# Expert tree of a graph layer: a ring of 37 weight pairs instead of 34, another order of the levels, and output tiles summed and sent one by one around the last level

### What is the reference?

```python
        for _ in range(DEPTH + 1):
            all_nodes.append(current)
            score = jnp.einsum('td,td->t', flat_x, w1s[current]) + b1s[current]
            all_logits.append(score)
            choice = ((jnp.sign(score) + 1.0) / 2.0).astype(jnp.int32)
            current = current * 2 + choice + 1
        ...
        for i in range(DEPTH + 1):
            nodes_i = all_nodes[i]
            t_i = jnp.einsum('td,tdo->to', flat_x, w2s[nodes_i]) + b2s[nodes_i]
            out = out + t_i * path_weights[:, i][:, None]
        return out.reshape(B, S, OUTPUT_WIDTH)
```

### Which lines change?

Four things change.

1. The ring has 37 slots (`RING` counts matrices, 74). Its three new slots lie over columns that held other tiles of the tree stage, so `xs`, `gwT`, `lhs2`, `sel` and `first` move 3072 columns up, and `reg` grows by 3072 columns (12288 bytes of each partition).
2. The levels come in the order 6, 3, 2, 4, 7, 5, 1. Level 1 has two nodes, both fixed, so its nine moving products only serve spilling nodes: unit k writes window k + 1, which is now written into the code (`at_w`).
3. The ten bias units move: three stand in levels 6, 3 and 4, five in level 2, and the last two at (7, 68) and (5, 20). The stores of `acc` become four: tiles 0 to 3 after the bias unit (4, 12), rows 0 to 63 of tile 4 after (7, 68), the rest after (5, 20).
4. The sums of the output tiles are done tile by tile, four instructions of 64 x 128 each (`tile_out`). Tile j waits only for its own two windows (`used` at unit 2j of level 1) and for all of GpSimd's additions. Tile 0's sums stand in VectorE's program between the masks of the last but one and of the last unit. Each indirect DMA waits for its own tile's four sums.

```diff
-RING = 68
+RING = 74
-ORDER = (6, 3, 1, 4, 7, 2, 5)
+ORDER = (6, 3, 2, 4, 7, 5, 1)
+END = ORDER[-1]
-B2_AT = tuple([(1, k) for k in range(2, 9)] + [(2, k) for k in range(4, 7)])
+B2_AT = ((6, 36), (3, 8), (2, 4), (2, 5), (2, 6), (2, 7), (2, 8), (4, 12), (7, 68), (5, 20))
-        reg = sb("reg", [128, 25768 + 14232])
+        reg = sb("reg", [128, 25768 + 17304])
...
-            e.wait_ge(added, UP[B2_AT[-1]] + 1)
+            e.wait_ge(added, UP[B2_AT[2 * NT - 3]] + 1)
             e.dma_start(out[0:4 * TP, :].rearrange("(t p) d -> p t d", p=TP), acc[:, 0:NT - 1, :]).then_inc(s_acc, 16)
-            e.dma_start(out[4 * TP:4 * TP + 112, :], acc[0:112, NT - 1, :]).then_inc(s_acc, 16)
+            e.wait_ge(added, UP[B2_AT[2 * NT - 2]] + 1)
+            e.dma_start(out[4 * TP:4 * TP + WIN, :], acc[0:WIN, NT - 1, :]).then_inc(s_acc, 16)
+            e.wait_ge(added, UP[B2_AT[2 * NT - 1]] + 1)
+            e.dma_start(out[4 * TP + WIN:4 * TP + 112, :], acc[WIN:112, NT - 1, :]).then_inc(s_acc, 16)
             e.dma_start(out[4 * TP + 112:N, :], acc[112:LAST, NT - 1, :]).then_inc(s_acc, 16)
-            e.wait_ge(s_acc, 48)
+            e.wait_ge(s_acc, 64)
...
-                e.wait_ge(os_ready, 4 * (j // 2 + 1))
+                e.wait_ge(os_ready, 4 * (j + 1))
...
+            def tile_out(j):
+
+                e.wait_ge(used, BASE[END] + 2 * j + 1)
+                e.wait_ge(added, len(UPPER))
+                for h in range(2):
+                    for q in range(2):
+                        cols_q = slice(q * D // 2, (q + 1) * D // 2)
+                        e.tensor_tensor(os_[h * WIN:(h + 1) * WIN, j, cols_q], moved[:, j, h, cols_q],
+                                        fixed[q * WIN:(q + 1) * WIN, j, h, :], ALU.add).then_inc(os_ready, 1)
...
-            e.wait_ge(used, U)
-            e.wait_ge(added, len(UPPER))
...
+                    if l == END and k == 7:
+                        tile_out(0)
+            for j in range(1, NT):
+                tile_out(j)
...
-                    at_w = within(at[u % RU] & 4095, (NW - 1) * D)
+                    at_w = (k + 1) * D if l == END else within(at[u % RU] & 4095, (NW - 1) * D)
...
-    nc = _bacc.Bacc("TRN2", target_bir_lowering=False, num_devices=1)
+    nc = _bacc.Bacc("TRN2", target_bir_lowering=False, num_devices=1, dynamic_dma_scratch_size=4096)
```

More of the change, by code:

```diff
@@ L287, in graph_layer @@
         starts = part16(reg_q, 5160, 128, BF16, R)
-        sel = part16(reg_q, 13080, 3 * LEVELS, BF16, LEVELS, 128)
-        first = part(reg_q, 13592, 1, U)
-        gwT = part(reg_q, 10520, 128, 2, R)
+        sel = part16(reg_q, 16152, 3 * LEVELS, BF16, LEVELS, 128)
+        first = part(reg_q, 16664, 1, U)
+        gwT = part(reg_q, 13592, 128, 2, R)
         xsT = part(reg_w, 1280, 128, 2, R)
@@ L301, in graph_layer @@
         nrow = reg_w[:, 0:2 * R].bitcast(I32)
-        xs = [part(reg_q, at, 128, 2, R) for at in (11800, 9048)]
+        xs = [part(reg_q, at, 128, 2, R) for at in (14872, 12120)]
         lhs = part(reg_w, 4672, 128, NLHS, 2, WIN)
-        lhs2 = part(reg_q, 13592, 128, NLHS, 2, WIN)
+        lhs2 = part(reg_q, 16664, 128, NLHS, 2, WIN)
         consts = w_root[:, 0, :]
@@ L1454, in masked @@
                                               op1=ALU.mult)
+            moved = ps_flat[0:WIN, 0:2 * NT * D].rearrange("p (j h d) -> p j h d", j=NT, h=2)
+            fixed = acc2.rearrange("p (j h d) -> p j h d", j=NT, h=2)
+            def tile_out(j):
[6 more added lines that the diff above has]
+                                        fixed[q * WIN:(q + 1) * WIN, j, h, :], ALU.add).then_inc(os_ready, 1)
             e.wait_ge(s_sort, 4)
```

### Where does the old version spend its time?

One profiled execution on the slowest core, in us unless ns is written; L12 is line 12 of the kernel. 1 busy time (PEld: TensorE's weight loads), 2 busy tenths in 40 slices (PEclk: granted clock), 3 DMA queues, 4 the chain that ended last, 5 costly groups with the idle time before them and its releaser, 6 DMA issues.

```text
span 342.3 us, 9235 instructions
## 1 busy us (share of the span) xinstructions
PE 315.8 (92%) x2685; PEld 227.6 (67%) x2691; DVE 235.3 (69%) x681; ACT 161.9 (47%) x497; POOL 127.9 (37%) x249
## 2 busy tenths in 40 slices
PE   7998999999999999798999999999999997999910
PEld 2577879998878887574556666666666663667900
DVE  3846969964466447769889877798776664677650
ACT  2455765531261634392436664354666653535600
POOL 6400001004030405263036665655555553454555
PEclk9999999999999999899999999999999999999975
DMA  6981413829999200005375999999999999997015
GB/s 173 301 164 31 136 47 102 191 81 318 387 387 386 93 0 1 2 1 182 127 247 188 390 386 387 386 385 383 344 364 388 387 384 386 389 386 276 3 15 61
DMA packets 52595, 79.09 MB, mean 231 GB/s; under 512 B 3447, under 2 KB 20035, under 8 KB 52548
## 3 DMA queue, kind: packets, MB, share of 16 engines
q1 hardware_dynamic: 51138, 77.09, 65.0%
q0 software_dynamic: 720, 0.64, 1.6%
q10 hardware_dynamic: 690, 0.77, 0.7%
HBM read 77.21 MB, written 1.30 MB: 229 GB/s over the span
## 4 chain that ended last, share of the span: by engine, by line
PE 83%; DVE 7%; DMA 4%; POOL 2%; issue 2%; ACT 1%; POOLq 1%; DVEq 0%; ACTq 0%
PE ps L1504 80%; DMA reg<-in_L_ffn_w2s_dram 4%; PE ps L1507 3%; POOL out_dram L662 1%; DVE reg L1497 1%; DVE reg L1014 1%; POOLq L117 1%; DVE acc L1243 0%; DVE reg L1360 0%; DVE shift L1238 0%; ACT rstd L830 0%; DVE stats L1248 0%; DVE stats L1228 0%; POOL reg_w L650 0%; DVE acc L1078 0%
## 5 line engine op out<-in xcount | busy, mean ns | idle before, releaser
L1504 PE MATMUL ps<-reg 128*64 128x256 f32 (+9 forms) x1519 | 217.3, 298 | 1.4 <-DVE reg L1360 0.9
L1504 PE MATMUL ps<-reg,reg_w 128*64 (+1 forms) x688 | 155.6, 384 | 2.2 <-issue 1.6
L1504 PEld LDWEIGHTS ps<-reg 128*64 128x64 f32 (+6 forms) x1521 | 146.2, 130 | 13.8 <-issue 3.1
L1504 PEld LDWEIGHTS ps<-reg,reg_w 128*64 128x64 f32 (+1 forms) x688 | 93.2, 138 | 50.8 <-issue 7.7
L650 POOL TENSOR_TENSOR reg_w<-reg_w 128x128 f32 x150 | 71.9, 480 | 85.1 <-ACT reg_w L917 76.5
L1452 DVE SCALAR_TENSOR_TENSOR reg_w<-reg_w,nid,reg 128x128 f32 x167 | 64.4, 389 | 31.3 <-PE ps L1504 27.8
L916 ACT COPY reg_w<-ps 64x128 f32<-64x128 f32 x150 | 39.3, 262 | 63.7 <-PE ps L1504 63.7
L1452 DVE SCALAR_TENSOR_TENSOR reg<-reg_w,reg 128x128 f32 x150 | 53.6, 357 | 0.2 <-issue 0.2
L917 ACT COPY reg_w<-ps 64x128 f32<-64x128 f32 x150 | 39.0, 260 | 3.6
L1504 PE MATMUL ps<-reg_w,reg 128*128 128x256 f32 (+1 forms) x104 | 26.2, 369 | 0.0
L1014 DVE TENSOR_TENSOR reg<-reg,spare 125x1320 bf16<-125x1320 f16 (+3 forms) x28 | 24.2, 885 | 1.4 <-PE ps L1504 1.4
(11 more groups left out here) (277 smaller groups left out, 301.1 us busy)
## 6 DMA issues: line engine op xcount, KB each, us to landing
reg<-in_L_ffn_w2s_dram SPq DMA_DIRECT2D x127, 512.0 KB, 11.5
reg<-in_edge_attr_dram SPq DMA_DIRECT2D x13, 336.0 KB
reg<-in_L_gnn_Wc_dram SPq DMA_DIRECT2D x3, 512.0 KB, 5.3
reg<-in_L_gnn_Wn_dram SPq DMA_DIRECT2D x3, 256.0 KB, 4.3
out_dram<-acc SPq DMA_DIRECT2D x1, 512.0 KB
reg<-in_edge_attr_dram SPq DMA_DIRECT2D x13, 39.0 KB
reg<-in_L_mix_w_qkv_dram ACTq DMA_DIRECT2D x1, 384.0 KB, 4.5
reg<-in_x_dram ACTq DMA_DIRECT2D x2, 128.0 KB, 2.7
```

Of the source, the lines that this page charges most:

```text
L1504: return e.matmul(to, lhsT, rhs, start=start, stop=stop, skip_group_check=True)
```

### How fast was the old version?

| | us |
|---|---|
| runs of the kernel before | 341.58, 343.1, 344.15 (median 343.1) |
| the profiled execution, its device time | 344.0 |
| its span, first to last instruction | 342.3 |
| TensorE busy in the span | 315.8 (92%) |
| VectorE busy | 235.3 (69%) |
| ScalarE busy | 161.9 (47%) |
| GpSimd busy | 127.9 (37%) |

### What was predicted before the run?

It saw the tree as TensorE bound, load bound for seven pairs, then TensorE bound, with GpSimd's DMA chain last; 342.3 - 3.8 - 4.85 = 333.65 us of span, median 334.4 us, range 332.0 to 338.5.

### What happened to the run time?

The kernel now needs 1.4% less time.

| | before | after |
|---|---|---|
| runs, us | 341.58 to 344.15, median 342.65 (4) | 336.74, 338.71, 338.75, 338.98, median 338.73 |
| the profiled execution: span, device time | 342.3, 344.0 | 337.2, 338.98 |
| TensorE's last product ends (T) | 326.5 | 327.2 |
| first indirect DMA starts | 330.38 | 325.29 |

The change makes the kernel faster: the ratio is 0.9859 with the interval 0.9821 to 0.9897, a gain of 1.4% where 2.5% was forecast. The direction was right. 338.73 us lies 0.2 us above the upper end of the range; the ratio, put on the 343.1 us that the forecast started from, gives 338.3, just inside it. A second measurement gave 337.73 against 343.57, ratio 0.9852 (0.9802 to 0.9902). Some executions of these kernels take a few per cent longer at a lower granted clock; the medians and ratios in this text leave them out.

What follows compares the result with a forecast made beforehand.

Steps and rivals of the forecast that it cites:

- its own sign: Prediction is wrong if TensorE's end moves under 3 us, or lies over 13 us before the span's end.
- rivals A: Ring's later waits eat the loads' lead; T stays, only the end gains: 338.2 us; chance 0.10.
- Rival B: GpSimd late at the end: table load costs 2.75 us, first DMA 2.3 us later; 336.7 us; chance 0.13.
- The ring's own gain: Tree, level 7: loads three pairs earlier, 3.1 to 3.9 us regained, 3.8 taken; T from 326.5 to 322.7.
- The failed step: Tree: swapping levels 1 and 2 costs TensorE nothing, 30 units after level 7 in both orders.
- the first term: Tree's term in the sum: 3.8 us off the span, through T moving earlier.
- The end: From T to the span's end: T + 10.95 instead of T + 15.8, 4.85 us less.
- The bias (5, 20): End stage, GpSimd: its addition takes a gap of 0.28 and 0.9 us, ending at T - 5.6.
- The load of the window numbers: GpSimd's table load before adding (1, 0): 0.5 us taken, between 0 and 2.75.
- The last store of `acc`: Behind the bias of (5, 20): lands at T - 2.6, between T - 3.1 and T - 1.6, beside tile 0's sums.
- Tile 0's sums: VectorE at the end: four sums take 1.22 us, ready at T - 2.4.
- The DMA's own pace beside the sums: End: second and third indirect DMA slowed beside sums, 1.77 against 1.54 us each, 0.45 us in all.

Runs made afterwards that it cites:

- ring37_only: Kernel before with only the 37-slot ring and the smaller DMA scratch, old order and old end; 340.36 us, ratio 0.9878 to before.
- ring34_new_order: Changed kernel with the old ring of 34 slots, keeping the new order and new end; 342.86 us, ratio 0.9963 to before.
- thin_level5: Changed kernel loading only the first matrix of each of level 5's sixteen pairs, same products run, output not the reference's; 333.37 us.

### Why was the prediction partly wrong?

By its own sign the prediction was wrong: T was to move by at least 3 us, and it moved 0.7 us the other way. That the total still came out near the upper end of the range is luck: that end was there for rivals A and B, and the mechanism of neither showed.

**The ring's own gain was right.** 3.8 us were forecast, and ring37_only shows 151.9 - 148.0 = 3.8. Pairs 34 to 36 go out at once, the window near 180 us fills, and the later waits don't eat the lead. (The dip near 245 us is smaller with the ring alone, 365 and 373 GB/s on its page; it is gone only with the new order too.)

**The failed step** is the sentence "The level swap itself is therefore worth nothing in TensorE's time". It counted the units behind level 7 (30 in both orders) and held that "the loads of levels 5 and 1 are ahead by the same 4 us". Ahead of their old time, yes; but they are also wanted sooner. Before, level 2 with 9 units and only two pairs stood between level 7 and level 5, a pause in which the loads got ahead. Now level 5 with its 16 pairs follows directly on level 7 with its 64. TensorE wants level 5's pairs 9 units = 7.8 us earlier, and they come 5.4 us earlier (the ring's three pairs, and level 1's pair, which now comes behind them). By the trace of after, the last pair of level 5 (pair 125) lands at 310.21; 1.44 for its unit (5, 11), and 18 units behind it (nine spilling ones of level 5, nine of level 1): 310.21 + 1.44 + 18 x 0.8635 = 327.2, which is T. Before, the pair in question was 126, landed 315.64, with only nine units behind it: 324.9, less than the 326.5 that level 7 set, so it never showed. The check needed one landing time of the trace of before: 315.64 less four pairs of 1.36 is 310.2, and the bound 327.2 follows. ring34_new_order and thin_level5 take this from an argument to a measurement: the order costs 4.8 us with the old ring (4.4 with the new one, 152.4 - 148.0), and with lighter loads of level 5 all but 0.7 us of it is gone.

In terms of the sum: the first term should have been +0.5 instead of -3.8 (T from the first unit 151.9 to 152.4).

**The end was right in its steps, and 0.9 us too small.** Forecast 4.85 us, measured 15.78 - 10.04 = 5.74.
- The bias (5, 20) ends at T - 6.0 (forecast T - 5.6), the last addition at T - 4.3 (T - 3.6). The load of the window numbers cost nothing that shows: 0.27 us of idle before the addition of (1, 0), where I had put 0.5 and a bound of 2.75. Rival B falls with it. The last store of `acc` landed at 322.81 by its semaphore, T - 4.4 (T - 2.6), so it held nothing up.
- Tile 0's sums end at T - 2.95 (T - 2.4), the last mask at T - 2.6, and the first DMA starts at T - 1.9 (T - 1.4), 1.05 us behind its sums.
- The DMA's own pace beside the sums: 0.45 us were added for contention, and it was zero. The second DMA lasts 1.55 with VectorE's sums beside it all the time, the fifth 1.54 with none. So the first call's 1.77 is not the sums' doing. By the Trainium skill ("SBUF — State Buffer", "SBUF: two separate sides") such sums, with one operand in PSUM, don't hold up GpSimd; the trace agrees, 1.55 against 1.54.
- A slip without effect on the total: the "6.2 us" for the other tiles' sums counts all five tiles; the other four took 5.0 us.

**Rival A** gave 338.2 us, near the measured value, but by another mechanism, one that ring37_only refutes: the lead is not lost in the ring's waits, it is spent on the order. A number that fits is no proof of its story.

The account between forecast and measurement of the profiled span: 333.65, plus 4.3 for level 5 and level 7's waits, less 0.9 at the end, plus 0.2 of the graph layers, makes 337.25, against 337.2.

### What carries over to other kernels?

Where a stream of loads and an engine run near the same rate, reorder on paper first: for each group of loads, its last landing plus the work behind it is a lower bound of the end, and the latest bound counts. A stage with much work and few bytes is a pause for the loads; moving it to the end makes the end cheap to finish, but its pause then helps no load. A gain (three slots) and a loss (an order) of the same size look together like a change that did nothing, so each is to be run by itself.

### What did the hardware show that was not expected?

- **Gaps in the landings.** Pairs land 1.36 us apart, but about every sixteenth one 2.3 us behind the one before: pairs 74, 89, 105 and 121 in the changed kernel, others in other kernels (71, 86, 102 and 121 in ring34_new_order). So each gap costs 0.95 us; the first three are level 7's, the last is level 5's. One of a pair's 16 parts is late then: of pair 105 the 15th landed at 280.50 us and the last at 282.50, of pair 104 at 279.16 and 280.19 (times from the trace's records of the semaphore). An 8 KB packet of the instructions' queue q14 starts near each (236.5, 258.1, 280.2 and 302.6 us), but five more such packets between 240 and 300 us have no gap beside them. More waits in SyncE's program moved no gap, while that queue's packets went from 23 to 26. What makes the gaps stays open.
- **The first indirect DMA** of a row takes 1.77 us and the others 1.54 to 1.55 in every kernel here, and it starts 1.05 us behind the sums that it waits for (in thin_level5's trace records of sums are missing), against 0.30 us between two that wait for nothing.
- **The first half of the program** differs by 1.9 us between two profiles of the changed kernel (the first unit ends at 174.8 us in one, at 172.9 in the other), far more than the tree, which repeats to 0.01 us (152.39 in both).
